# Moving the elementwise multiplies of the recurrence from GpSimd to VectorE

## What was changed

Four pieces go from GpSimd's list to VectorE's: `cross`, the scaling of `quad` (into `amplitude`), `turned_real`, and the second half of `turned_back`. `cross(i)` stands right after `step_parts(i)`, except for slab 0, where statistics of slab 2 come between. GpSimd's remaining mask parts then wait only for their own inputs and for the weight parts ahead of them in its list.

```diff
@@ VectorE
+            def cross(i):
+                dve.wait_ge(a_ready, i + 1)
+                tt(quad[i % 2], a1, a2, ALU.mult).then_inc(q_ready, 1)
...
                 tt(root[i % 2], root[i % 2], amp[i % 2], ALU.mult).then_inc(fr_ready, 1)
+                tt(quad[i % 2], quad[i % 2], amp[i % 2], ALU.mult).then_inc(fi_ready, 1)
...
                 tt(t3, root[i % 2], s, ALU.mult)
                 dve.wait_ge(fi_ready, i + 1)
-                link(tt(t4, quad[i % 2], c, ALU.mult))
+                k = mark(tt(t4, quad[i % 2], c, ALU.mult))
+                wait(dve, slab_done, i)
+                tt(t1, root[i % 2], c, ALU.mult)
+                after_step(k)
                 tt(t3, t3, t4, ALU.add if i == OWN else ALU.subtract).then_inc(mi_ready, 1)
+                k = mark(tt(t2, quad[i % 2], s, ALU.mult))
+                return k
+
+            def turned_real(i, k):
+                after_step(k)
+                tt(t1, t1, t2, ALU.subtract if i == OWN else ALU.add).then_inc(mr_ready, 1)
...
                 tt(b1[:, cols], g[0][:, cols], c, ALU.mult)
-                link(tt(b2_[:, cols], g[1][:, cols], s, ALU.mult))
+                k = mark(tt(b2_[:, cols], g[1][:, cols], s, ALU.mult))
+                tt(b3[:, cols], g[0][:, cols], s, ALU.mult)
+                after_step(k)
                 tt(hm[:, 0, cols], b1[:, cols], b2_[:, cols], ALU.subtract).then_inc(hr_ready, 1)
+                link(tt(b4[:, cols], g[1][:, cols], c, ALU.mult))
+                tt(hm[:, 1, cols], b3[:, cols], b4[:, cols], ALU.add).then_inc(hi_ready, 1)
@@ GpSimd
             for i in (0, 1):
-                cross(i)
                 rstd(0, mv1, rs1, 0, SUB, var1, rs1_ready, i + 3)
-            for i in (0, 1):
-                turned_real(i)
             for n in SPLIT_AT[0]:
                 chunk_low(n)
-            cross(2)
-            masks_low(range(3), q_ready, 3)
-            cross(3)
-            masks_low((3, 4), q_ready, SLABS)
-            for i in (2, 3):
-                turned_real(i)
-            masks_low(range(5, 2 * PAIRS), mr_ready, SLABS)
-            for b in range(2):
-                turned_back(b)
+            masks_low(range(2 * PAIRS), chunk_rest, rests[SPLIT_AT[0][-1]])
```

More of the change, by code:

```diff
@@ L1112, in _ @@
             x_stats(2)
+            cross(0)
             real_part(0)
             step_parts(1)
+            cross(1)
             ln1(2)
@@ L1125, in _ @@
             amplitude(0)
-            turned_imag(0)
+            turned_real(0, turned_imag(0))
             sum_imag(0)
@@ L1130, in _ @@
             phases(2)
-            turned_imag(1)
+            turned_real(1, turned_imag(1))
             step_parts(2)
+            cross(2)
             phases(3)
@@ L1136, in _ @@
             step_parts(3)
+            cross(3)
             radius(0)
@@ L1148, in _ @@
             amplitude(2)
-            turned_imag(2)
+            turned_real(2, turned_imag(2))
             sum_imag(2)
@@ L1152, in _ @@
             sum_real(2)
-            turned_imag(3)
+            turned_real(3, turned_imag(3))
             own_inputs()
@@ L1509, in rstd @@
                 tt(rs[:, first:first + count], var_eps[:, i, first:first + count], powers[:, 1, 0:count], ALU.pow).then_inc(signal, 1)
[L1511 to L1537, removed]
             def low(out, value, high, high_ready, n, signal):
```

## The program it belongs to

```python
xh = x @ W_in + b_in
gate_x = sigmoid(block_diag(xh, W_gx, b_gx))
gate_a = sigmoid(block_diag(xh, W_ga, b_ga))
log_a_re = -8.0 * gate_a * softplus(a_real)
log_a_im = a_imag * gate_a
a = exp(complex(log_a_re, log_a_im))
a_sq = exp(complex(2.0 * log_a_re, 2.0 * log_a_im))
xr, xi = split(xh, 2, axis=-1)
xc = sqrt(1.0 - a_sq) * (complex(xr, xi) * gate_x)
h = linear_scan(a, xc)
out = concatenate([h.real, h.imag], -1) @ W_out + b_out
```

## The kernel as it stood

| what | us |
|---|---|
| time, median of 3 runs | 291.5 (290.75 to 292.21) |
| span of the profiled execution, slowest core | 288.9 |
| TensorE (PE) busy | 219.4 |
| VectorE (DVE) busy | 170.9 |
| GpSimd (POOL) busy | 144.4 |
| ScalarE (ACT) busy | 123.7 |
| VectorE busy in 30 to 60, 60 to 90, 90 to 120 us | 27.11, 29.14, 28.99 |
| VectorE busy in 140 to 160, 160 to 180 us | 14.32, 3.17 |

### Profiler output for the unedited kernel

How to read it: one execution, slowest core, us unless ns; L and a number is a source line. 1 busy time by engine, 2 the same in 40 slices (tenths; PEclk the granted TensorE clock), 3 DMA queues, 4 the chain that set the end, 5 groups by cost and what they waited for, 6 DMA issues and landing times. The chain is left out here.

```text
span 288.9 us, 3002 instructions; the slowest of 8 cores (284.3 to 288.9 us)
## 1 busy us (share of the span) xinstructions
PE 219.4 (76%) x990; PEld 147.0 (51%) x990; DVE 170.9 (59%) x350; ACT 123.7 (43%) x208; POOL 144.4 (50%) x129
## 2 busy tenths in 40 slices
PE   0689621990899840551799799999999999999990
PEld 0643221480877640340656465667566655765690
DVE  0579978999999999999668401630132023203225
ACT  1337666809459820602368361442545154302210
POOL 0130332886824389588647291587285637510312
PEclk9999955796559995558569759999999999999997
DMA  6948000022041420104116035240242020000002
GB/s 137 307 126 265 22 0 0 1 70 68 8 129 49 114 71 1 34 7 130 32 48 143 1 85 148 69 123 2 79 133 68 0 86 0 2 0 0 0 2 73
DMA packets 13905, 19.03 MB, mean 66 GB/s; under 512 B 2241, under 2 KB 12098, under 8 KB 13890
## 3 DMA queue, kind: packets, MB, share of 16 engines
q1 hardware_dynamic: 13170, 18.70, 22.7%
q10 hardware_dynamic: 720, 0.13, 0.5%
HBM read 18.31 MB, written 0.52 MB: 65 GB/s over the span
## 5 line engine op out<-in xcount | busy, mean ns | idle before, releaser
L1032 DVE TENSOR_TENSOR tmp<-tmp,bank_r 128x512 f32<-128x512 f32 (+1 forms) x12 | 8.2, 687 | 50.0 <-ACT tmp L1209 37.9
L386 PE MATMUL bank_yy<-late 128*128 128x128 f32 (+2 forms) x192 | 27.1, 310 | 9.9 <-issue 9.9
L1503 POOL TENSOR_TENSOR hid_lo<-tmp,hid_hi 128x512 fp32r<-128x512 f32 (+1 forms) x15 | 20.3, 1363 | 27.6 <-ACT hid_hi L1209 27.4
L386 PEld LDWEIGHTS bank_yy<-late 128*128 128x128 f32 x192 | 26.9, 227 | 11.6 <-issue 11.6
L1503 POOL TENSOR_TENSOR raw<-raw,gu_hi 128x480 f32<-128x480 f32 x16 | 20.2, 1286 | 11.2 <-ACT gu_hi L1209 11.2
L1209 ACT ACTIVATE hid_hi<-tmp 128x512 fp32r<-128x512 f32 (+1 forms) x15 | 9.3, 632 | 23.3 <-DVE tmp L1040 23.3
L399 PE MATMUL bank_yy<-ident,late 128*128 128x128 f32 x32 | 6.9, 389 | 13.9 <-DVE late L775 13.9
L1503 POOL TENSOR_TENSOR var_eps<-mv,powers 128x2 f32<-128x2 f32 (+1 forms) x10 | 3.4, 336 | 27.9 <-DVE mv L763 27.9
L1209 ACT ACTIVATE late<-bank_yy 16x480 f32<-16x480 f32 (+1 forms) x12 | 8.5, 712 | 18.1 <-POOL mask_w L1503 16.9
L1054 DVE TENSOR_TENSOR lr_d<-bank_d,wrep 128x512 f32<-128x512 f32 x4 | 2.8, 691 | 20.8 <-PE bank_d L386 20.8
L1209 ACT ACTIVATE gu_hi<-raw 128x480 fp32r<-128x480 f32 x16 | 8.9, 594 | 14.2 <-DMA raw<-in_w_gu 14.2
(11 more groups left out here) (318 smaller groups left out, 709.6 us busy)
## 6 DMA issues: line engine op xcount, KB each, us to landing
late<-in_w_gu SPq DMA_DIRECT2D x16, 240.0 KB, 3.5
raw<-in_w_gu SPq DMA_DIRECT2D x16, 240.0 KB, 2.9
late<-in_x SPq DMA_DIRECT2D x4, 512.0 KB, 7.4
raw<-in_w_down SPq DMA_DIRECT2D x4, 256.0 KB, 3.4
raw<-in_w_qb SPq DMA_DIRECT2D x4, 224.0 KB, 2.7
raw<-in_s_qb SPq DMA_DIRECT2D x4, 224.0 KB, 3.2
raw<-in_w_sgu SPq DMA_DIRECT2D x4, 176.0 KB, 3.9
raw<-in_w_dqa SPq DMA_DIRECT2D x4, 160.0 KB, 2.4
```

The lines of the kernel that those rows point to most:

```text
L386: return nc.tensor.matmul(out, lhs, rhs, start=start, stop=stop, skip_group_check=True)
L1032: tt(t[0:m, :], t[0:m, :], bank_r[0:m, :], ALU.mult).then_inc(srep_taken, 1)
L1503: return nc.gpsimd.tensor_tensor(out, a, b_, op)
```

## On the chip

New time over old: 1.005, so close to no change.

The changed kernel takes 292.76 us (median; 291.7 to 293.95) against 291.4 us for the kernel before in the same series. The ratio is 1.005, with a 95% interval of 1.0031 to 1.0068: it is slower by half a per cent, about 1.4 us. A speed-up of about 3 us had been forecast.

What follows compares the result with a forecast made beforehand. VectorE was taken to set the pace until about 129 us. Gains in slabs, scans and turning back, less the cost of the cross products, were summed to about 3 us less: 288.6 us, range 285.8 to 291.4 us.

Steps and rivals of the forecast that it cites:

- stay, still disturb VectorE, and only shift in time: GpSimd's low parts and mask parts beside VectorE: they remain, disturb it as before at other times; no cost was given.
- this way to a slower end: GpSimd, free early, puts seven or eight low parts, about 1 us each, on full VectorE: near 294 us; slower by over 0.5%: 0.10.
- the whole turn back: Turning back on VectorE, half tile 0.88 to about 0.4 us: all counted on the path, from 5.7 to about 4.4 us.
- the two engines hold each other up: Rotation: VectorE operations beside GpSimd's take 1.64 to 1.75 instead of 0.69 us, so the path already pays for the moved work.
- the price of the rotation: Rotation from 52.14 to 57.14 us: seven VectorE operations instead of three, about 4.6 us, 0.4 us less.
- The lengthening put at 2.8 us in the phases of slab 2: Slab 1: four added VectorE operations (2.6 us) replace 2.8 us of lengthening in the phases of slab 2.
- The terms for slabs, cross products and scans: Slabs 0 and 2 gain 0.4 us each; cross products cost 2.6, remove about 1.9 us; scans lose 0.4 us of lengthening.
- 0.4 us for slab 3: Rotation of slab 3: said to gain about the same as slabs 0 and 2, which gain 0.4 us each.

## Looking back

### Why the prediction was wrong

**The main cause.** The kernel became 1.4 us slower because GpSimd's remaining work (the low parts of mask weights, here called mask parts, and of other weights, the weight parts), freed from the queue behind the moved work, now runs at other places beside VectorE's full stage. A mask part of 1.2 to 1.6 us lengthens an operation of VectorE from 0.68 to 1.69 us, and a weight part does the same. Up to the turn back, where the scanned own slab is rotated back, the mask parts lengthen VectorE by 6.0 us instead of 4.7, and the last two weight parts by 1.5 us instead of nothing: 2.8 us more (durations less those of the same lines undisturbed, medians of the eight cores). When the last three mask parts, and with them the weight parts behind them in the list, were held back until the rotation of the own slab was done, their sum fell from 7.5 to 6.2 us, the kernel took 0.997 (0.995 to 0.999) of the time before instead of 1.005 (1.0031 to 1.0068), and the turn back began 102.4 us after VectorE's first phase scan instead of 103.7 us.

**The first step that failed** was the sentence that GpSimd's low parts and mask parts "stay, still disturb VectorE, and only shift in time". It gave them no price. For the four weight parts at 67.60 us it was right: they lengthen four operations by 2.8 us before and after. For the rest it was not. The early mask parts now lengthen VectorE by 4.0 us instead of 2.8. One of them, which before began 0.09 us behind a VectorE operation that kept its 0.68 us, and then ran beside a reciprocal (0.95 us, unchanged), now takes an operation to 1.72 us. The last two weight parts had come behind the start of the turn back, at 127.13 us; now they come at 112.31 us and take two products to 1.70 and 1.21 us. The last three mask parts cost about the same, 1.9 and 2.0 us. With all eight mask parts 8 columns wide instead of 480 (the rest of the low part left out), the turn back began 4.7 us earlier in the kernel before and 7.1 us earlier in the changed one, and there the changed kernel was ahead by 1.0 us. Of the 2.3 us between the two shifts (4.73 and 7.07 us), the mask parts are about 1.3 us, and the rest is the weight parts, which then also land elsewhere. The prediction named this way to a slower end, but priced it near 294 us and thought it unlikely.

**The second step that failed** was to count the whole turn back, 5.7 to 4.4 us. Its size was right: it now takes 4.3 us. But only the first half tile holds up TensorE. It was ready 2.65 us after the start of the turn back and is now ready after 2.35 us, a gain of 0.3 us. Behind it TensorE needs 3.4 to 3.8 us for the first half of the projection, so the second half waits for TensorE, not for VectorE. The timelines of TensorE and VectorE in the changed kernel:

```profile
127.56 6.49 PE L386 MATMUL bank_yy<-w_out,late 128*128 128x256 f32 x16 [13.26 <-DVE late L953]
```

```profile
129.12 0.42 DVE L953 TENSOR_TENSOR late<-acts 128x256 f32<-128x256 f32 x1
...
131.35 0.76 DVE L759 BATCH_NORM_STATS2 bn<-bank_yy 128x6 f32<-128x256 f32 x2 [1.41 <-PE bank_yy L386]
...
134.09 0.76 DVE L759 BATCH_NORM_STATS2 bn<-bank_yy 128x6 f32<-128x256 f32 x2 [1.69 <-PE bank_yy L386]
```

VectorE has turned back at 129.54 us, does two small operations and then waits twice for TensorE, 1.41 and 1.69 us. The stretches of the changed kernel say at what clock TensorE works:

```profile
125.00:130.00 5.00, 2.44 (x6) 2.00 (x7) 4.84 (x15) 0.00 (x0) 0.00 (x0) 0.50 0.00 0
130.00:135.00 5.00, 4.05 (x12) 2.87 (x10) 1.87 (x10) 0.00 (x0) 2.12 (x3) 0.68 0.02 5
```

A granted clock of 0.50 is the lower level, 1.2 GHz, after TensorE had been idle for 13.26 us. In the kernel before it is 0.50 too where the projection starts, at 125.77 us, and the first statistics come 3.9 us later. VectorE has no idle time ahead of them there, so these 3.9 us are VectorE's, and TensorE needs no more than them: the longer turn back all but fitted into TensorE's time. Counted from the start of the turn back, the first statistics come 6.6 us later before and 6.1 us after, so 0.4 us of the shorter turn back arrives there and the rest is idle time. Giving the imaginary half back to GpSimd made the turn back 1.4 us longer, let it end 1.2 us later and left the time where it was (1.0048 against 1.005).

**What held.** The observation that the two engines hold each other up was right, and so was the price of the rotation: 4.6 us had been forecast for seven operations, 4.3 us were measured, against 5.0 us for three before. So the rotation of slab 0 gained 0.7 us, not 0.4. (The lengthening put at 2.8 us in the phases of slab 2 is 2.6 us.) The terms for slabs, cross products and scans add up to a gain of 1.1 us ahead of the turn back. With the masks made small in both kernels, the changed one is ahead by 1.0 us at that point, although its weight parts still cost it 0.4 us, which they do not in the other: the moved work alone gains about 1.4 us.

**The sum again.** The forecast's own terms add up to 2.4 us (with 0.4 us for slab 3), which it rounded up to "about 3". The moved work gained 0.3 us more than its terms, the turn back 1.0 us less, and GpSimd's remaining work, priced at nothing, cost 2.8 us more: 2.4 us less becomes 1.1 us more. Measured are 1.0 us more at the start of the output projection and 1.4 us more in the time. The remaining 0.4 us is not explained; it is within the spread of what follows: from there to the end the cores of one execution differ by over 4 us, before and after.

### What to carry to other kernels

Moving work off an engine also lets the rest of its queue run earlier, and that rest needs a price at the place where it will land. Where VectorE and GpSimd slow each other, moved elementwise work can be free or better (here it gained about 1.4 us), but what stays on GpSimd should be timed beside VectorE operations that read PSUM or in VectorE's idle time; one wait on a late semaphore turned this change from 0.5% slower to 0.3% faster. Later is not better by itself: the same three mask parts cost 1.9 us beside two tiny operations in the kernel before and 0.9 us when held back, by what they happened to meet. A shorter tail of an engine counts only as far as the next engine waits for it: look at which half of the tail it waits for.

### What the runs showed of the hardware

- A GpSimd operation on only 16 partitions (16x480, about 1.2 us) lengthened a 128x512 operation of VectorE from 0.68 to 1.69 us, as much as a 128x512 operation of GpSimd did (1.64 to 1.75 us). With fewer columns, 16x8 and 0.21 to 0.26 us long in slab 2's rotation, VectorE's operations beside it stayed at 0.68 us. Even a VectorE operation on 128x3 or 128x6 values went from 0.15 and 0.17 to 1.05 and 1.16 us beside a 16x480 one.
- How the two starts lie to each other matters: a 128x512 product begun 0.06 us before a mask part took 0.68 us and the mask part 1.69 us instead of 1.20, while one begun 0.12 us behind a weight part took 1.70 us. Beginning first was no full shelter: in another core of the changed kernel an operation begun 0.38 us before a weight part took 0.85 us (L861).
- Undisturbed 128x512 products with two SBUF inputs start 0.60 us apart, though each shows 0.68 us; seven of them with one wait between took 4.3 us.
- The stretch of VectorE up to the turn back repeats to 0.1 us over eight cores in the kernel before, while the stretch behind it, where TensorE's granted clock changes between its two levels at other moments in each core, spreads over more than 4 us (in 160 to 170 us the granted clock of the eight cores was between 0.59 and 1.00).
